# First two tiles of h as plain float32 in block 0, block 1's loads and z tiles in another order, and the last block's y in two column halves

## The edit

The products of group 0 of block 0 are single float32 matmuls of h_plain and adj; h_plain is the scaled h of tiles 0 and 1, held in a sum buffer, and its hi and lo parts are made at the end of the head for blocks 1 to 3. The splits of the first adj tiles are gone. In the head, the variance plus epsilon is folded into the next operation, and the statistics of tiles 6 and 7 stand after the low part of tile 4. At the step from block 0 to 1, t is split before the bias is added and before group 0 of block 1 is split; the order of loads and of z tiles in block 1 is another, and the z tiles there stand after groups 3 and 6. The last block of y is computed in two halves of 256 columns, each copied, turned, added and stored by itself.

```diff
@@ -22,9 +22,10 @@
 RAWS, TRS, SUMS = 3, 3, 9
-WARM_UP = 48
+WARM_UP = 32
 EPS = 1e-5
@@ -45,6 +46,8 @@
     [(b, g) for b in (2, 3) for g in range(NG)]
+Y_PARTS = [(0, 0, BT), (1, 0, BT), (2, 0, BT), (3, 0, 2), (3, 2, BT)]
 LOADED = [(b, g) for b, g in LAST if b < NB - 1 or g == 0]
@@ -110,6 +113,7 @@
     h_raw = sum_raw[:, 4:6, :].rearrange("p h (t d) -> p (h t) d", d=D)
+    h_plain = sum_raw[:, 8, :].rearrange("p (t d) -> p t d", d=D)
     w_raw = sum_raw[:, 6:8, :].rearrange("p h (c d) -> p (h c) d", d=D)
...
@@ -172,8 +177,9 @@
             return step_used, s - s // NG + 1
-        def low_done(s):
-            return a_lo_vec, s + 1
+        def split_count(t):
+            return t - 1 if t >= 2 else NT - 1 + t
         def tr_slot(j):
@@ -218,9 +224,7 @@
                 elif s >= RAWS:
-                    sp.wait_ge(*low_done(s - RAWS))
-                    if s == RAWS:
-                        sp.wait_ge(a_lo_pool, 1)
+                    sp.wait_ge(*(step_done(0) if s == RAWS else (a_lo_ready, s - RAWS)))
                 sp.dma_start(view, adj_t[s // NG, s % NG, :, :]).then_inc(of, 16)
@@ -256,20 +260,24 @@
             load_sym(0)
+            load_group(NG)
             load_sum(1, 0)
             load_tr(1, 0)
+            load_group(NG + 1)
             load_sum(1, 1)
-            for s in range(NG, NG + RAWS):
-                load_group(s)
+            load_group(NG + 2)
+            sp.wait_ge(h_lo_ready, NT)
+            load_sum(2, 0)
             load_tr(1, 1)
-            sp.wait_ge(h_lo_ready, NT)
-            load_sym(2)
-            load_group(NG + 3)
+            load_tr(2, 0)
+            load_sum(2, 1)
             sp.wait_ge(w_lo_ready, ND)
             load_sum(3, 0)
+            load_group(NG + 3)
+            load_tr(2, 1)
             load_tr(3, 0)
+            load_sum(3, 1)
             load_group(NG + 4)
-            load_sum(3, 1)
             load_tr(3, 1)
@@ -323,10 +331,10 @@
                 load_late(u)
-            for b in range(NB):
-                sp.wait_ge(y_ready, b + 1)
-                sp.dma_start(out[b, :, :, :], result[:, b, :, :]).then_inc(out_done, 16)
-            sp.wait_ge(out_done, 16 * NB)
+            for i, (b, t0, t1) in enumerate(Y_PARTS):
+                sp.wait_ge(y_ready, i + 1)
+                sp.dma_start(out[b, :, t0:t1, :], result[:, b, t0:t1, :]).then_inc(out_done, 16)
+            sp.wait_ge(out_done, 16 * len(Y_PARTS))
         @block.gpsimd
@@ -335,11 +343,6 @@
                                     base=0, pattern=[[-1, P]], channel_multiplier=1).then_inc(identity_made, 1)
-            first = slice(0, BW)
-            pool.wait_ge(a_hi_ready, 1)
-            nc.gpsimd.tensor_tensor(a_lo[:, 0, first], a_raw[:, 0, first], a_hi[:, 0, first].bitcast(FP32),
-                                    ALU.subtract).then_inc(a_lo_pool, 1)
             pool.wait_ge(bias_in, 16)
@@ -357,14 +360,18 @@
                 if s > 0:
-                    pe.wait_ge(*low_done(s))
+                    pe.wait_ge(a_lo_ready, s)
                 def part(c, k):
                     t, m, n = GK * g + k, slice(c * P, (c + 1) * P), slice(k * BW, (k + 1) * BW)
-                    if s == 0 and c == 0:
-                        pe.wait_ge(*((a_lo_pool, 1) if k == 0 else low_done(0)))
-                    if b == 0 and c == 0:
-                        pe.wait_ge(h_lo_ready, t + 1)
+                    if s == 0:
+                        if c == 0:
+                            pe.wait_ge(first_in[k], 16)
+                            pe.wait_ge(plain_ready, k + 1)
+                        return nc.tensor.matmul(acc[:, bank(b, c), :], h_plain[:, k, m], a_raw[:, 0, n],
+                                                start=t == 0, stop=False)
+                    if c == 0 and (b == 0 or g == 0):
+                        pe.wait_ge(h_lo_ready, split_count(t))
                     if t == 0 and BT * b + c >= len(RING):
@@ -417,21 +424,21 @@
                     layer1(b, g)
-                    if b > 0 and g == 2:
+                    if (b, g) in ((1, 3), (2, 2), (3, 2)):
                         add_z_tile(BT * b - 4)
                         add_z_tile(BT * b - 3)
-                    if 0 < b < NB - 1 and g == 5:
+                    if (b, g) in ((1, 6), (2, 5)):
                         add_z_tile(BT * b - 2)
...
             add_z_tile(11)
-            def turn(to, of, by, ready):
+            def turn(to, of, by, ready, blocks=range(BT)):
                 n = by.shape[1]
-                for i in range(BT):
+                for i in blocks:
                     for half in range(0, P, OWN):
@@ -444,47 +451,70 @@
             ins.then_inc(z_bank_done, 1)
-            for t in range(NT - BT, NT - 1):
-                add_z(t, 1)
+            add_z(NT - 4, 1)
+            add_z(NT - 3, 1)
             turn_z(0)
+            add_z(NT - 2, 1)
             add_z(NT - 1, 1).then_inc(z_bank_done, 1)
-            for u, (b, g) in enumerate(LAST):
-                if u == 2:
-                    turn_z(1)
+            def last(u, cols, to):
+                b, g = LAST[u]
                 pe.wait_ge(z_ready, 1 + (g in OTHER_GROUPS))
...
                 for k in range(GK):
-                    ins = nc.tensor.matmul(acc[OWN * k:OWN * (k + 1), Y_BANK[b], :], z_own[:, GK * g + k, :],
-                                           view[:, k * BW:(k + 1) * BW], start=g == 0, stop=g == NG - 1)
+                    ins = nc.tensor.matmul(acc[OWN * k:OWN * (k + 1), to, cols], z_own[:, GK * g + k, :],
+                                           view[:, k * BW + cols.start:k * BW + cols.stop],
+                                           start=g == 0, stop=g == NG - 1)
                 if g == NG - 1:
                     ins.then_inc(y_done, 1)
-                if (b, g) in ((1, NG - 1), (2, 2), (3, 2)):
-                    b = (0, 1, 2)[((1, NG - 1), (2, 2), (3, 2)).index((b, g))]
-                    pe.wait_ge(y_copied, b + 1)
-                    if b == 2:
-                        pe.wait_ge(z_ready, 1)
-                    turn(TURN_BANK[b], uppers[:, b, :, 0:P], fold, y_turned)
-            pe.wait_ge(y_copied, NB)
-            pe.wait_ge(z_ready, 2)
-            turn(TURN_BANK[NB - 1], uppers[:, NB - 1, :, 0:P], fold, y_turned)
+            def turn_y(b):
+                pe.wait_ge(y_copied, b + 1)
+                if b == 2:
+                    pe.wait_ge(z_ready, 1)
+                turn(TURN_BANK[b], uppers[:, b, :, 0:P], fold, y_turned)
+            whole, n = slice(0, BW), len(LAST) - NG
+            for u in range(n):
+                if u == 2:
+                    turn_z(1)
+                last(u, whole, Y_BANK[LAST[u][0]])
+                if LAST[u] == (1, NG - 1):
+                    turn_y(0)
+                if LAST[u] == (2, 2):
+                    turn_y(1)
+            for h in range(2):
+                if h:
+                    pe.wait_ge(y_copied, 1)
+                for g in range(NG):
+                    last(n + g, slice(h * BW // 2, (h + 1) * BW // 2), Y_BANK[h - 1])
+                    if g == 4 and h == 0:
+                        turn_y(2)
+                    if g == 4 and h == 1:
+                        pe.wait_ge(y_copied, NB)
+                        pe.wait_ge(z_ready, 2)
+                        turn(TURN_BANK[NB - 1], uppers[:, NB - 1, :, 0:P], fold, y_turned, (0, 1))
+            pe.wait_ge(y_copied, NB + 1)
+            pe.wait_ge(y_ready, 1)
+            turn(TURN_BANK[0], uppers[:, NB - 1, :, 0:P], fold, y_turned, (2, 3))
         @block.scalar
...
                 act.wait_ge(of, 16 * fills)
-                if s >= 2:
+                if s > 2:
                     act.wait_ge(*step_done(s - 2))
...
                 act.wait_ge(mean_ready, i + 1)
-                if t >= 4:
-                    act.wait_ge(h_lo_ready, t - 3)
+                if t >= 6:
+                    act.wait_ge(h_lo_ready, split_count(t - 4))
                 nc.scalar.activation(h_raw[:, t % 4, :], xb[:, t, :], ACT.Relu, bias=neg_mean[:, t:t + 1])\
@@ -523,19 +553,13 @@
                   .then_inc(root_ready, 1)
-            def first_half(k):
-                cols = slice(k * BW, (k + 1) * BW)
-                act.wait_ge(first_in[k], 16)
-                nc.scalar.copy(a_hi[:, 0, cols], a_raw[:, 0, cols]).then_inc(a_hi_ready, 1)
-            root_head(0)
-            center(0, 0)
-            split_h(0, 0)
-            first_half(0)
-            root_head(1)
-            center(1, 1)
-            first_half(1)
-            split_h(1, 1)
+            for t in range(2):
+                root_head(t)
+                center(t, t)
+                act.wait_ge(centered, t + 1)
+                act.wait_ge(rstd_ready, t + 1)
+                nc.scalar.activation(h_plain[:, t, :], h_raw[:, t, :], ACT.Copy, scale=rstd[:, t:t + 1])\
+                  .then_inc(plain_ready, 1)
             split_a(1)
@@ -548,12 +572,18 @@
```

(95 more changed lines are left out.)

## The computation

```python
h = relu(layernorm(x))
x = x + adj @ (h @ W) + bias                 # layer 1
h = relu(layernorm(x))
s = (adj + adj.T) * 0.5 + eye                # layer 2
dinv = where(rowsum(s) > 0, rowsum(s) ** -0.5, 0)
c = dinv[:, None] * s * dinv[None, :]
x = x + (adj @ c) @ h                        # computed as adj @ (c @ h)
```

## Baseline

| | us |
|---|---|
| median of 3 runs (lowest, highest) | 302.23 (301.57, 302.59) |
| the profiled execution | 301.66 |
| its span, slowest core | 299.3 |
| span of the 8 cores | 298.0 to 299.3 |
| TensorE busy | 288.4 (96%) |
| VectorE busy | 175.8 (59%) |
| ScalarE busy | 73.7 (25%) |
| TensorE busy from 92 to 262 us of the span | 170.0 |
| mean granted clock of TensorE, by core | 0.997 to 1.0 |

### Its profile

How to read it: one execution, slowest core, us unless ns; L and a number is a source line. 1 busy time by engine, 2 the same in 40 slices (tenths; PEclk the granted TensorE clock), 3 DMA queues, 4 the chain that set the end, 5 groups by cost and what they waited for, 6 DMA issues and landing times.

```text
span 299.0 us, 4343 instructions; the slowest of 8 cores (298.0 to 299.3 us)
## 1 busy us (share of the span) xinstructions
PE 288.4 (96%) x1408; PEld 210.5 (70%) x1408; DVE 175.8 (59%) x367; ACT 73.7 (25%) x111; POOL 26.0 (9%) x19
## 2 busy tenths in 40 slices
PE   7878999999999999999999999999999999999995
PEld 7756888778857858888758678888588887344442
DVE  2789997899578344878911636879614756310100
ACT  4568785500130112301112214011111120100100
POOL 0100000000036000003700000009000000000000
PEclk9999999999999999999999999999999999999999
DMA  5999799948951899991269998628999999991001
GB/s 121 340 305 280 227 310 315 301 161 262 331 194 57 241 306 330 349 271 54 70 221 302 286 253 290 196 45 226 248 313 342 354 350 318 301 336 52 20 18 35
DMA packets 22997, 69.74 MB, mean 233 GB/s; under 512 B 2240, under 2 KB 5312, under 8 KB 22976
## 3 DMA queue, kind: packets, MB, share of 16 engines
q1 hardware_dynamic: 22976, 69.48, 74.1%
HBM read 68.94 MB, written 0.52 MB: 232 GB/s over the span
## 4 chain that ended last, share of the span: by engine, by line
PE 70%; DMA 11%; DVE 9%; issue 6%; SPq 2%; ACT 2%; DVEq 0%; ACTq 0%
PE acc L353 17%; PE acc L354 16%; PE acc L355 16%; PE acc L405 10%; PE acc L461 9%; DMA a_raw<-adj_t 5%; DMA tr_raw<-adj_t_rows 3%; DMA xb<-x 2%; PE acc L436 1%; DVE a_lo L596 1%; DVE stats L600 1%; DVE sum_raw L731 1%; DVE h_lo L645 1%; DVE t_lo L689 1%; SPq L227 1%
## 5 line engine op out<-in xcount | busy, mean ns | idle before, releaser
L353 PE MATMUL acc<-a_hi,h_hi 128*128 128x512 f32 x256 | 100.6, 393 | 3.6 <-DVE h_lo L645 3.5
L354 PE MATMUL acc<-a_lo,h_hi 128*128 128x512 f32 x256 | 99.7, 389 | 0.0
L355 PE MATMUL acc<-a_hi,h_lo 128*128 128x512 f32 x256 | 99.6, 389 | 0.0
L353 PEld LDWEIGHTS acc<-a_hi,h_hi 128*128 128x128 f32 x256 | 48.0, 188 | 18.7 <-issue 8.9
L355 PEld LDWEIGHTS acc<-a_hi,h_lo 128*128 128x128 f32 x256 | 48.1, 188 | 10.2
L596 DVE TENSOR_TENSOR a_lo<-a_raw,a_hi 128x1024 fp32r<-128x1024 f32 x27 | 36.3, 1343 | 31.8 <-ACT a_hi L482 31.7
L354 PEld LDWEIGHTS acc<-a_lo,h_hi 128*128 128x128 f32 x256 | 48.1, 188 | 9.7
L482 ACT CAST a_hi<-a_raw 128x1024 fp32r<-128x1024 f32 x27 | 28.3, 1048 | 91.4 <-PE acc L355 86.7
L731 DVE SCALAR_TENSOR_TENSOR sum_raw<-sum_raw,tr_raw 128x1024 f32<-128x1024 f32 x27 | 37.6, 1413 | 10.7 <-DMA tr_raw<-adj_t_rows 9.4
L347 POOL TENSOR_TENSOR xb<-xb,bias_sb 128x512 f32<-128x512 f32 x12 | 23.9, 2023 | 176.1 <-DVE xb L766 176.1
L405 PE MATMUL acc<-sum_raw,xb 128*64 128x512 f32 x108 | 27.4, 597 | 0.5 <-DVE xb L766 0.5
(11 more groups left out here) (75 smaller groups left out, 195.0 us busy)
## 6 DMA issues: line engine op xcount, KB each, us to landing
tr_raw<-adj_t_rows SPq DMA_DIRECT2D x31, 512.0 KB, 9.6
a_raw<-adj_t SPq DMA_DIRECT2D x27, 512.0 KB, 7.1
sum_raw<-adj SPq DMA_DIRECT2D x27, 512.0 KB, 9.4
late<-adj_t SPq DMA_DIRECT2D x26, 512.0 KB, 13.7
xb<-x SPq DMA_DIRECT2D x7, 512.0 KB, 8.7
xb<-adj SPq DMA_DIRECT2D x5, 512.0 KB, 9.0
tr_raw<-adj_t SPq DMA_DIRECT2D x3, 512.0 KB, 9.6
sum_raw<-weight SPq DMA_DIRECT2D x4, 256.0 KB, 6.2
```

Of the source, the lines that this page charges most:

```text
L353: nc.tensor.matmul(dst, wh, mh, start=first, stop=False)
L354: nc.tensor.matmul(dst, wh, ml, start=False, stop=False)
L355: return nc.tensor.matmul(dst, wl, mh, start=False, stop=last)
```

## Measured

The edit cost 1.3% of the run time.

| | before | after |
|---|---|---|
| median of 4 runs (lowest, highest), us | 302.06 (301.57, 302.59) | 306.14 (304.93, 306.30) |
| the profiled execution, us | 301.66 | 304.93 |
| its span, slowest core, us | 299.3 | 303.3 |
| span of the 8 cores, us | 298.0 to 299.3 | 299.6 to 303.3 |
| mean granted clock, by core | 0.997 to 1.0 | 0.989 to 0.998 |

The ratio is 1.0126, 95% interval 1.0094 to 1.0158: slower by 1.3%, about 4 us. In some executions of any kernel the cores of one die run at a lower granted clock and the time is longer; ratios here are taken from the other executions.

The account below looks back on a forecast made before the run. TensorE, busy 96% of the span, was taken as the bound, so only its early waits and the tail could pay. +0.4 - 1.5 - 0.3 = -1.4, less some 0.2 for later z loads: 301.0 us from 302.2, range 299.5 to 303.0.

Parts of the forecast that it names:

- group 3 of block 1 now waits some 0.5 us for its split behind the scale of g: Step to block 1: this new wait was to cancel the 0.5 us saved in front of the first z tiles, net 0.
- the step to block 1: From block 0 into block 1: the waits for t_lo, 1.5 us, should go; z tiles and group 3 net 0; -1.5 us.
- strongest way to the other side: Block 1: tile 3's last transposed half lands late, group 3's split about 88 us; costs 2.5 us, 303.5 us; slower 0.22.
- The start of block 0: Head: group after the plain matmuls about 1.0 us sooner, but group 3 at about 30.1 us instead of 29.7; net +0.4 us.
- The chain through the later statistics: Head: 4.75 us from ScalarE's root to TensorE's start, strung behind tiles 6 and 7's statistics, puts group 3 at about 30.1 us.
- The tail: Last block of y in halves: copy and add save about 0.4 us, shorter matmuls give back up to 0.2; -0.3 us.

## Afterwards

### Why the prediction was wrong

301.0 us were predicted and 306.1 measured, outside the range of 299.5 to 303.0, and slower where faster was forecast.

**The main cause.** The z tiles of block 1 were moved from behind its group 2 to behind its group 3. Behind group 2 they had covered the time in which VectorE splits group 3's adj tiles. VectorE still splits these only after it has made g, which hangs on a late load. TensorE reached group 3 with nothing to do and waited 3.0 to 4.3 us on the eight cores (3.7 on the slowest), and six of them then ran at a lower granted clock for a while, which made that group last 7.3 us instead of 5.5 on the slowest (7.1 to 8.5 us on the six, 5.6 on the two others). With that split alone taken ahead of g, the z tiles left where they are, the ratio to the kernel before fell from 1.0126 to 0.9998 (0.9954 to 1.0043). Moving only the z tiles, in the kernel before, cost 0.5% (0.1 to 1.0); putting only them back in the changed kernel gave back half of the loss (1.0066).

**The step that failed** is the term "group 3 of block 1 now waits some 0.5 us for its split behind the scale of g", set to zero against the 0.5 us saved ahead of the z tiles. Mechanism and place were right, the size was not: 3.7 us of wait and 1.8 us of clock. With TensorE through with group 2 at 85.5 us, as the prediction has it, a wait of 0.5 us needs the 1.2 us split to start at about 84.8 (worked out here; the prediction does not state it). It started at 85.8 to 89.4 us by core, 89.3 on the slowest, right behind g, since the last transposed half of tile 3 landed at 83.1 us there. TensorE was ready for group 3 at 83.6 to 87.5 us. So a wait stood on every core, and what the head and the step to block 1 gained on six cores was waited away there. The prediction had this as its strongest way to the other side (g late, the split at about 88 us, 2.5 us, 303.5 us), and gave slower 0.22. It left out what the clock adds: on the slowest core it stood at 1.00 before the wait, fell to 0.58 in the stretch 93 to 96 us and was back at 1.00 from 96 us. The Trainium skill, page "TensorE: Matmul & The Clock Gate", section "Loop structure matters more than you think", sketches a long DMA wait between matmuls as what takes the engine's clock down ("PE goes cold"). The trace agrees for six cores, here with a wait for VectorE, while two cores that waited 3.2 and 3.3 us kept 1.00. A wait on this engine is to be priced above its length.

**The start of block 0** was put at +0.4 us. The group behind the plain matmuls was predicted 1.0 us earlier, and it and the next came 1.2 us earlier; the third was predicted at 30.1 us and came at 29.0 to 31.3. The chain through the later statistics was right. Missed was that group 3's load now waits until the plain matmuls have read its buffer (issued at 15.48 instead of 11.96 us) and holds the x loads behind it, the next of them at 18.15 instead of 16.07 us. VectorE waited up to 1.3 us for x, TensorE 2.1 us on the slowest core, and the clock was 0.50 there from 32 to 34 us. With those x tiles loaded first and the weights later, on top of the earlier split, the wait was 1.2 us on every core, the clock stayed at 1.00 in the head, and the kernel took 0.9948 of the time before (0.9931 to 0.9965).

**The step to block 1** was predicted at -1.5 us. On the slowest core the first wait for t_lo, 0.7 us, is gone, and t times W takes 70.51 - 59.63 = 10.88 us instead of 12.54: -2.4 us, more than predicted. The three short waits between those matmuls were recorded as 0.8 us together, yet without them the stretch is 1.7 us shorter. Head and step together left block 1 starting 0.2 us later than before on the slowest cores, where 1.1 us earlier was predicted; on the six cores with a full clock in the head it started at 67.2 to 68.9 us, against 69.6 to 70.7 before.

**The tail** was predicted at -0.3 us; from the first matmul of y to the end it takes 33.7 us instead of 34.3, so -0.6. The final z tiles with their transposition gave another 0.5 us (11.2 instead of 11.7), which the prediction did not have.

What stays open is why the transposed half of tile 3 lands so late. On the slowest core of the changed kernel it was issued at 77.2 us, when the sum of tile 2 had freed its buffer (the prediction's way to the other side said 76), and took 5.9 us; in the kernel before it was issued at 70.9 and took 10.2. With the z tiles, the loads and the order of the sums of block 1 all put back, four cores waited at most 1.3 us for g and four 3.0 to 5.6 us, and the ratio was 1.0119. So the earlier issue alone does not cure it, and what sets that landing was not tried by itself.

### What to carry to other kernels

When filler work is moved past a step of the main chain, look at what that step waits for in the other engines' program order: behind group 2 the z tiles, 3.6 us of work, ran while VectorE did group 3's split, which had stood behind g all along; behind group 3 they cover nothing. The cheap repair is to issue the main chain's split ahead of the work that hangs on a late load; here it took back the whole loss and left a wait of 0.6 to 2.2 us at group 4. A buffer that is read by a slower operation is freed later, and the load that waits for it holds every later load of the same issue queue: put loads that need no buffer ahead of it.

### What the runs showed of the hardware

- Around a wait of 3.0 to 4.3 us the granted clock of six of eight TensorEs was low for some 3 to 7 us, and that of two was not. The length of the wait does not tell them apart: 3.0 us was followed by a low clock, 3.2 and 3.3 us were not. In the head a wait of 2.1 us was followed by 0.50 from 32 to 34 us. The cost was 1.8 us on top of 3.7 on the slowest core and up to 3.0 us on another. The Trainium skill, page "TensorE: Matmul & The Clock Gate", section "What's actually happening", lists two states of this clock, 1.2 and 2.4 GHz. The 0.50 of that stretch is the lower of the two, and the 0.58, 0.67 and 0.85 of others are stretches that hold both.
- Four plain float32 matmuls of 128 x 128 by 512 columns took 3.67 us together, 0.9 us each, where three fp32r ones of that size take 0.69 us at full clock (24 in 5.5 us). The plain product costs TensorE more, and what it saves is on VectorE, ScalarE and GpSimd.
- Cores with the same program drift apart on one load: in the run with z tiles, loads and sums put back, spans ran from 295.8 to 305.3 us, and the transposed half of tile 3 took 11 us from issue on the slowest core and 6.0 on the fastest. The time of the kernel is that of the unluckiest core, so work that hangs on a load needs slack for the worst one.
